# Cross-attention scores in four row strips of TensorE, with two masked versions of q instead of eight

## What was changed

Heads are laid out anew: strip g of 32 partitions holds heads 4g to 4g+3, two per chunk c of kT (the columns of Wq, Wk and bq, bk are reordered on the host). A score matmul contracts over the 32 partitions of one strip and yields two heads of 128 columns, so a tile has eight matmuls of 256 columns in place of four of 512, each group g in a bank of its own (S0, S1, QA, QB). Within a strip only two heads share a chunk, so two masked versions of q do; they are written straight from PSUM with a scale of 0 or 1 and a bias masked likewise. All scores are now issued together, ahead of the router matmuls, and wait for QA and QB to be copied out; the copy of x2T_hi moves behind those two copies on ScalarE. VectorE gets three small operations ahead of the steady part (the parity masks and two masked biases).

```diff
 CW = P // GH
+QR = 2 * HD
 
...
         x1T = sb("x1T", [P, KC, P])
-        qT = sb("qT", [P, KC, P])
-        q_blk = sb("q_blk", [P, HC, KC, P])
+        q_blk = sb("q_blk", [P, 2, KC, P])
         ex = sb("ex", [P, H, P])
...
         U = bank("U")
+        score_banks = (S0, S1, QA, QB)
 
...
                         pe.wait_ge(r3_done, tC)
-                    if n == 1 and tQ is not None:
-                        pe.wait_ge(qk_out, tQ + 1)
+                    if n == 1 and tD is not None:
+                        pe.wait_ge(exp_done[2], tD + 1)
                     for c in range(KC):
...
                         pe.wait_ge(hid_done[0], tC)
-                    if n == 1 and tQ is not None:
-                        pe.wait_ge(v_out, tQ + 1)
+                    if n == 1 and tD is not None:
+                        pe.wait_ge(exp_done[3], tD + 1)
                     for c in range(KC):
...
 
-                def scores(g):
+                def scores():
                     if tB is None:
                         return
-                    if g == 0:
-                        pe.wait_ge(kT_out, tB + 1)
-                        if tC is None:
-                            pe.wait_ge(r1_done, tB + 1)
-                        else:
-                            pe.wait_ge(hidT_out[1], tC + 1)
-                    elif g == 1 and tD is not None:
+                    pe.wait_ge(kT_out, tB + 1)
+                    pe.wait_ge(q_out, tB + 1)
+                    if tC is None:
+                        pe.wait_ge(r1_done, tB + 1)
+                    else:
+                        pe.wait_ge(hidT_out[1], tC + 1)
+                    if tD is not None:
                         pe.wait_ge(r2_done, tD + 1)
-                    elif g >= 2:
-                        pe.wait_ge(exp_done[g - 2], tB + 1)
-                    c, h0 = g * GH // HC, g * GH % HC
-                    if c == 0:
-                        pe.wait_ge(q_spread, HC * tB + h0 + GH)
-                    nc.tensor.matmul((S0, S1)[g % 2][:], kT[:, c], q_blk[:, h0:h0 + GH, c, :],
-                                     start=True, stop=True).then_inc(scores_done[g], 1)
+                    if tP is not None:
+                        pe.wait_ge(qk_out, tP + 1)
+                        pe.wait_ge(v_out, tP + 1)
+                    for c in range(KC):
+                        for g in range(SG):
+                            ins = nc.tensor.matmul(score_banks[g][:, D * c:D * c + D], kT[QR * g:QR * g + QR, c],
+                                                   q_blk[QR * g:QR * g + QR, :, c, :], start=True, stop=True,
+                                                   tile_position=(QR * g, 0))
+                            if c == KC - 1:
+                                ins.then_inc(scores_done[g], 1)
 
...
                     if after(tB, 1):
-                        pe.wait_ge(exp_done[2], tB)
+                        pe.wait_ge(exp_done[0], tB)
                     for c in range(KC):
...
                         pe.wait_ge(v_out, tP)
+                    if tB is not None and after(tB, 1):
+                        pe.wait_ge(exp_done[2], tB)
+                        pe.wait_ge(exp_done[3], tB)
                     for c in range(KC):
...
                     ins.then_inc(x2T_done, 1)
-                scores(0)
-                scores(1)
+                scores()
                 if tD is not None:
...
                     ins.then_inc(router_done, 1)
-                scores(2)
-                scores(3)
                 values(0)
...
                         act.wait_ge(av_done, tB)
-                    nc.scalar.activation(flat(ex[:, GH * g:GH * g + GH]), (S0, S1)[g % 2][:], ACT.Exp,
+                    nc.scalar.activation(flat(ex[:, GH * g:GH * g + GH]), score_banks[g][:], ACT.Exp,
                                          scale=SCALE).then_inc(exp_done[g], 1)
-
-                def spread(h):
-                    if tB is None:
-                        return
-                    act.wait_ge(q_out, tB + 1)
-                    if after(tB, 1):
-                        act.wait_ge(scores_done[SG - 1], tB)
-                    nc.scalar.activation(q_blk[:, h], qT[:], ACT.Identity, scale=h_mask[:, h:h + 1]).then_inc(q_spread, 1)
 
...
                     if after(tB, 1):
-                        act.wait_ge(q_spread, HC * tB)
-                    for c in range(KC):
-                        ins = nc.scalar.activation(qT[:, c], T1[:, P * c:P * c + P], ACT.Identity,
-                                                   bias=bq_sb[:, c:c + 1])
+                        act.wait_ge(scores_done[SG - 1], tB)
+                    for c in range(KC):
+                        for m in range(2):
+                            ins = nc.scalar.activation(q_blk[:, m, c], T1[:, P * c:P * c + P], ACT.Identity,
+                                                       bias=bq_par[:, m, c:c + 1], scale=par[:, m:m + 1])
                     ins.then_inc(q_out, 1)
-                spread(0)
-                spread(1)
-                spread(2)
                 hidden_t(0)
                 hidden_t(1)
-                spread(3)
                 if tB is not None:
...
                     copy(v2[:, :, 0:HD], U[:, D:2 * D].rearrange("p (h d) -> p h d", d=HD)).then_inc(v2_out, 1)
-                spread(4)
-                spread(5)
                 if tD is not None:
...
                     nc.scalar.activation(x2[:], r2[:], ACT.Identity, bias=nmr2[:], scale=rstd2[:]).then_inc(x2_done, 1)
-                spread(6)
-                spread(7)
-                if tD is not None:
-                    act.wait_ge(x2T_done, tD + 1)
-                    copy(flat(x2T_hi[:]), T0[:, 0:D]).then_inc(x2T_hid, 1)
                 if tP is not None:
...
                     copy(v_in[:], QB[:, 0:D]).then_inc(v_out, 1)
+                if tD is not None:
+                    act.wait_ge(x2T_done, tD + 1)
+                    copy(flat(x2T_hi[:]), T0[:, 0:D]).then_inc(x2T_hid, 1)
                 exp(0)
...
             step(*tiles(-3))
+            act.wait_ge(c_bq, 2)
             act.wait_ge(l_cross, 16 * 4)
...
             dve.wait_ge(c_pool, 2)
+            dve.wait_ge(c_mask, 1)
+            nc.vector.tensor_reduce(par[:], h_mask[:].rearrange("p (j q) -> p q j", q=2), AX, ALU.add).then_inc(c_par, 1)
+            dve.wait_ge(c_par, 1)
+            for m in range(2):
+                nc.vector.tensor_scalar(bq_par[:, m], bq_sb[:], par[:, m:m + 1], None, ALU.mult).then_inc(c_bq, 1)
             step(*tiles(-2))
...
 
+    def paired(w):
+
+        return w.reshape(SG, KC, 2, HD, -1).transpose(1, 0, 2, 3, 4).reshape(w.shape)
+
     gu = np.stack([a["gate"], a["up"]]).reshape(2, 2, EH, KC, P, F).transpose(4, 3, 1, 0, 2, 5)
...
         "wqkv": rows(np.concatenate([a["wq"].T, a["wk"].T, a["wv"].T], axis=1)),
-        "wo": rows(a["wo"].T), "wq2": rows(a["wq2"].T), "wk2": rows(a["wk2"].T), "wv2": rows(a["wv2"].T),
-        "wo2": rows(a["wo2"].T), "bq": a["bq"].reshape(KC, P).T, "bk": a["bk"].reshape(KC, P).T,
+        "wo": rows(a["wo"].T), "wq2": rows(paired(a["wq2"]).T), "wk2": rows(paired(a["wk2"]).T), "wv2": rows(a["wv2"].T),
+        "wo2": rows(a["wo2"].T), "bq": paired(a["bq"]).reshape(KC, P).T, "bk": paired(a["bk"]).reshape(KC, P).T,
         "bv": a["bv"].reshape(KC, P).T, "bo": a["bo"], "gamma": a["gamma"], "beta": a["beta"], "rscale": a["rscale"].reshape(1),
...
```

More of the change, by code:

```diff
@@ L123, in decoder_layer @@
         h_mask = sb("h_mask", [P, HC])
+        par = sb("par", [P, 2])
+        bq_par = sb("bq_par", [P, 2, KC])
         iota_i = sb("iota_i", [P, E], I32)
@@ L224, in decoder_layer @@
             "c_zero", "c_ident", "c_pool", "c_iota", "c_v1", "c_ones", "c_low", "c_mask"))
-        c_dve, c_rs, c_gam, c_att, c_top = (sem(n) for n in ("c_dve", "c_rs", "c_gam", "c_att", "c_top"))
+        c_dve, c_rs, c_gam, c_att, c_top, c_par, c_bq = (sem(n) for n in (
+            "c_dve", "c_rs", "c_gam", "c_att", "c_top", "c_par", "c_bq"))
         c_bvw, c_bvwo, c_bo, c_ident_r, c_bo_hi, c_bo_lo = (sem(n) for n in (
@@ L238, in decoder_layer @@
         y_done = sem("y_done")
-        xT_hid, qk_out, v_out, attnT_out, ctxnT_out, x1T_out, q_out, x2T_hid, q_spread = (sem(n) for n in (
-            "xT_hid", "qk_out", "v_out", "attnT_out", "ctxnT_out", "x1T_out", "q_out", "x2T_hid", "q_spread"))
+        xT_hid, qk_out, v_out, attnT_out, ctxnT_out, x1T_out, q_out, x2T_hid = (sem(n) for n in (
+            "xT_hid", "qk_out", "v_out", "attnT_out", "ctxnT_out", "x1T_out", "q_out", "x2T_hid"))
         th_done, upw_done, hidT_out = sems("th_done", 2), sems("upw_done", 2), sems("hidT_out", 2)
```

## The computation

```python
# x: (16, 128, 256), ctx: (16, 128, 256), 16 heads of 16 columns
q = split_heads(x1 @ Wq.T + bq)          # 16 heads of 128 x 16
k = split_heads(ctx @ Wk.T + bk)
v = split_heads(ctx @ Wv.T + bv)
scores = einsum("bhsd,bhtd->bhst", q, k) / sqrt(16)      # 16 matrices of 128 x 128
scores = where(mask, clip(scores, -50, 50), -50)
probs = softmax(scores)
delta = einsum("bhst,bhtd->bhsd", probs, v) @ Wo.T + bo
x2 = layernorm(x1 + layernorm(0.05 * delta) * gamma + beta)
router = softmax(x2 @ router_w)          # top 2 of 8 experts
```

## Where the time went without the edit

| | before |
|---|---|
| time, median of 3 runs | 534.59 us (534.46 to 535.74) |
| span of the profiled execution | 532.7 us |
| VectorE (DVE) busy | 468.6 us, 88% |
| TensorE (PE) busy | 422.3 us, 79% |
| GpSimd (POOL) busy | 374.3 us, 70% |
| ScalarE (ACT) busy | 304.2 us, 57% |
| mean granted TensorE clock | 0.912 of full speed |

### One profiled run, no edit

One profiled execution on the slowest core, in us unless ns is written; L12 is line 12 of the kernel. 1 busy time (PEld: TensorE's weight loads), 2 busy tenths in 40 slices (PEclk: granted clock), 3 DMA queues, 4 the chain that ended last, 5 costly groups with the idle time before them and its releaser, 6 DMA issues. The chain is left out here.

```text
span 532.7 us, 8951 instructions
## 1 busy us (share of the span) xinstructions
PE 422.3 (79%) x2372; PEld 313.2 (59%) x2372; DVE 468.6 (88%) x1018; ACT 304.2 (57%) x776; POOL 374.3 (70%) x336
## 2 busy tenths in 40 slices
PE   3332836998998989897889989698978898989985
PEld 2221515575766758474757667484747575758673
DVE  3999997899899999999999999999999999775462
ACT  3122624475574748575656748485756657667653
POOL 2885977959596968969596969789695969271010
PEclk9665769799798979899999989998999989999999
DMA  6610101010010001000000000010100000010000
GB/s 198 245 41 1 31 1 30 2 30 12 1 31 10 30 10 30 10 30 10 8 31 0 30 10 30 10 30 10 30 10 7 23 1 22 11 30 2 11 10 10
DMA packets 11827, 14.27 MB, mean 27 GB/s; under 512 B 2080, under 2 KB 10656, under 8 KB 11552
## 3 DMA queue, kind: packets, MB, share of 16 engines
q1 hardware_dynamic: 11808, 14.05, 8.3%
HBM read 11.95 MB, written 2.10 MB: 26 GB/s over the span
## 5 line engine op out<-in xcount | busy, mean ns | idle before, releaser
L816 POOL TENSOR_TENSOR qk_pr<-qk 128x512 f32<-128x512 f32 x119 | 158.9, 1361 | 12.5 <-ACT qk L585 12.5
L826 POOL TENSOR_TENSOR av_pr<-p_self,v_dt 128x512 f32<-128x512 f32 x122 | 160.5, 1333 | 0.0
L901 DVE TENSOR_REDUCE s_self<-qk_pr 128x32 f32<-128x512 f32 x128 | 85.0, 672 | 6.5 <-POOL qk_pr L816 3.2
L916 DVE TENSOR_REDUCE av_self<-av_pr 128x32 f32<-128x512 f32 x128 | 84.6, 673 | 1.4 <-POOL av_pr L826 1.2
L942 DVE TENSOR_SCALAR ex<-ex,ex_top 128x512 f32<-128x512 f32 x64 | 64.4, 1024 | 3.1 <-ACT ex L623 3.1
L841 POOL TENSOR_TENSOR rstd<-ve,neg_half 128x1 f32<-128x1 f32 x16 | 8.8, 551 | 82.9 <-DVE nm L1008 82.9
L427 PE MATMUL S<-q_blk,kT 128*128 128x512 f32 x128 | 64.2, 626 | 0.0
L408 PE MATMUL G<-wd_sb,hidT 128*128 128x256 f32 x256 | 58.2, 380 | 0.7 <-ACT hidT L585 0.7
L632 ACT ACTIVATE q_blk<-qT,h_mask 128x256 f32<-128x256 f32 x128 | 57.9, 506 | 0.5
L437 PE MATMUL U<-ex,v 128*17 128x128 f32 x512 | 24.5, 289 | 39.2 <-DVE ex L942 39.2
L408 PEld LDWEIGHTS G<-wd_sb,hidT 128*128 128x128 f32 x256 | 47.4, 190 | 7.3 <-ACT hidT L585 1.5
(11 more groups left out here) (170 smaller groups left out, 1172.9 us busy)
## 6 DMA issues: line engine op xcount, KB each, us to landing
xT_in<-xT_dram SPq DMA_DIRECT2D x16, 128.0 KB, 2.2
x_in<-x_dram SPq DMA_DIRECT2D x16, 128.0 KB, 2.3
ctxT_in<-ctxT_dram SPq DMA_DIRECT2D x16, 128.0 KB, 2.0
wgu_in<-wgu_dram SPq DMA_DIRECT2D x1, 2048.0 KB, 7.4
out_dram<-o_sb SPq DMA_DIRECT2D x16, 128.0 KB, 1.7
wd_sb<-wd_dram SPq DMA_DIRECT2D x1, 1024.0 KB, 9.4
wqkv_in<-wqkv_dram SPq DMA_DIRECT2D x2, 384.0 KB, 3.4
wo_sb<-wo_dram SPq DMA_DIRECT2D x2, 256.0 KB, 3.8
```

What stands on the lines that cost most here:

```text
L816: nc.gpsimd.tensor_tensor(*qk_factors(n), ALU.mult).then_inc(qk_prod, step_count(tQ, n, QK_HELP))
L826: nc.gpsimd.tensor_tensor(*av_factors(n), ALU.mult).then_inc(av_prod, step_count(tA, n, AV_HELP))
L901: nc.vector.tensor_reduce(s_self[:, PH * n:PH * n + PH], qk_pr[:, PH * n:PH * n + PH], AX, ALU.add).then_inc(qk_summed, 1)
L916: nc.vector.tensor_reduce(av_self[:, PH * n:PH * n + PH], av_pr[:, PH * n:PH * n + PH], AX, ALU.add).then_inc(av_summed, 1)
```

## Measured

New time over old: 1.0078, so slower.

| | before | after |
|---|---|---|
| time, median of 14 runs each | 535.20 us (533.54 to 537.76) | 538.94 us (537.24 to 542.85) |
| ratio, with 95% interval | | 1.0078 (1.0057 to 1.0099) |
| span of the profiled execution | 532.7 us | 537.6 us |
| DVE, PE, ACT, POOL busy | 468.6, 422.3, 304.2, 374.3 us | 467.4, 406.0, 263.3, 373.6 us |
| mean granted TensorE clock | 0.912 | 0.842 |

A forecast was written before the change was run, and what follows sets the result against it. VectorE was taken to bound the steady part: nothing gained in the loop, 1 to 1.5 us back at the two ends, about 0.5 us lost at the start, so 0.8 us off 534.6: 533.8 us, 8 times in 10 between 531.5 and 538.5.

The forecast's parts named there:

- VectorE bounds the steady part, so the savings are worth nothing there: Loop: VectorE about 96% busy between 200 and 440 us; savings on ScalarE and TensorE worth nothing by themselves.
- Row strips overlap, the scores take 1.0 to 1.5 us instead of 4: TensorE scores, per tile: if row strips overlap as column strips do, an estimated 1.0 to 1.5 us instead of 4.
- Scores and router come just in time for VectorE: Loop step: scores about 300.7 to 302, first exponential done 302.7, router 302.9; 0.1 to 0.5 us to spare.
- At the two ends 1 to 1.5 us of VectorE's wait for exponentials comes back: Both ends of the kernel: of 3.1 us that VectorE waited for exponentials, 1 to 1.5 us comes back.
- The three small VectorE operations at the start cost 0.5 us: Start of the kernel: three small added VectorE operations cost about 0.5 us.
- the sum: Whole kernel: nothing in the loop, 1 to 1.5 us back at the ends, about 0.5 us cost; 0.8 us off.
- The strongest way to slower, the strips run one after another, 559 us: Loop: scores about 3.8 us in one piece, 1.9 us in each of some 13 tiles; any slowdown over 0.3%: 0.25.

## Looking back

### Why the prediction was wrong: the time that TensorE saved was paid back through its clock

The forecast was 533.8 us; the kernel took 538.94 us.

**The main cause.** The change made the kernel 0.8% slower (538.94 against 535.20 us) because it took work from TensorE just ahead of a stretch in which TensorE has little to do. The granted clock then stood at 0.50 instead of 1.00 when the gate matmuls (the first ones of the experts) of the next step began. These and the matmuls behind them took up to 1.6 times as long (0.63 instead of 0.40 us each) and followed one another every 0.43 instead of 0.23 us. Around the end of the loop the stretch from the last V matmuls to the output projection grew from 4.31 to 6.81 us, and VectorE waited for it. Two opposite interventions show it. With three useless 512-column matmuls (filler) put in every tile between the router and the V matmuls, and nothing of the change undone, the kernel took 533.01 us. With the scores of the kernel before made short by holding kT and q as fp32r, and nothing of the change in it, it took 538.50 us. In the traces the loss lies at the end: from the VectorE instruction attn near 428 us to the end of the execution it is 104.6 us before, 109.3 after, 104.4 with the filler, and 109.2 in the kernel before with short scores.

The Trainium skill, page "TensorE: Matmul & The Clock Gate", section "The HAM clock gate", says that the array's clock is throttled by default and that recent activity releases it, with 1.2 and 2.4 GHz as its two states. The traces here agree: stretches granted at 0.50 with 0.63 us per matmul, stretches at 1.00 with 0.40 us.

**VectorE bounds the steady part, so the savings are worth nothing there: right, and true of losses too.** Between the same instruction (attn) of two steps, at 133.00 and 428.08 us before and at 134.72 and 428.28 us after, the loop took 295.1 and 293.6 us, although the mean clock from 240 to 280 us went from 0.99 to 0.85. Filler for tiles 0 to 11 put the clock of that stretch back to 1.00, and the loop took 293.9 us, no less. In this loop, where TensorE had slack, the low clock cost nothing.

**Row strips overlap, the scores take 1.0 to 1.5 us instead of 4: right.** Two parts of 1.88 and 1.96 us became one of 1.14 us, 3.4 times less, for the same sixteen heads. The Trainium skill, same page, section "Packing small matmuls", gives 3.07 times as measured for four row tiles with K = 32 and N = 512. The trace here shows 3.4, with 256 columns per matmul after and 512 before, and that is what counts for this kernel.

**Scores and router come just in time for VectorE: right in the loop.** In the step looked at, neither the clip of the scores at 303.69 us nor the router maximum at 304.26 us had an idle VectorE before it. This step lies 0.86 us later than the one before the change (the sum r of the experts on VectorE began at 301.64 instead of 300.78 us); with that taken off, the router maximum comes at 303.40 us, where it had come at 303.41. The wait for the router over the whole run is 0.7 us, against 1.3 us before.

**At the two ends 1 to 1.5 us of VectorE's wait for exponentials comes back: wrong.** It was 3.1 us before and is 3.4 us after. This term did not fail by the clock alone, for with filler in every tile the wait is still 3.3 us. Short scores in the old order did bring it back: in the kernel before with nothing changed but the fp32r scores it fell to 0.6 us. In the kernel after, the scores of the first two tiles wait for the copy out of QB: TensorE stood idle for 0.56 and 0.41 us until ScalarE had made it, the scores began at 63.67 and 94.39 us instead of 63.10 and 93.68, and those of the second tile ran at half clock, in 2.1 us instead of 1.14. VectorE then waited 1.16 and 1.45 us for the first exponentials, where it had waited 0.66 and 0.18. So the new order does cost something at the start; no run put the old order back by itself.

How much of the lost time lies at the start is open. The attn near 105 us came 1.3 us late (106.28 instead of 104.98 us), with the clock at 0.50 from 96 to 106 us (0.73 before). With filler in every tile it came at 105.08 us, but with filler for tiles 0 to 11, which is the same at this point, at 107.65 us. By 428 us the kernel after was only 0.2 us behind.

**The three small VectorE operations at the start cost 0.5 us: not seen.** They took 0.16, 0.22 and 0.23 us near 11 us, and the first attn began at 46.44 us against 46.47 before.

**The step that failed** is the sum: nothing in the loop, 1 to 1.5 us back at the two ends, 0.5 us more at the start. It took TensorE's durations as fixed and put the effect of fewer matmuls on the others at nothing. At the end, where VectorE does wait for TensorE, the matmuls took longer at the lower clock, and the clock fell when TensorE had been less busy: 4.7 us more, where the sum had a gain. The trace before had the warning, a clock of 0.66 in the first 60 us (the number after the five engines) and 512-column matmuls of 0.63 us beside others of 0.39:

```profile
0.00:60.00 60.00, 20.32 (x65) 15.93 (x66) 50.47 (x74) 17.25 (x34) 38.52 (x38) 0.66 0.32 108
...
19.50 0.63 PE L358 MATMUL QA<-wqkv_lo,xT_hi 128*128 128x512 f32 x1
...
61.23 0.39 PE L358 MATMUL QA<-wqkv_lo,xT_hi 128*128 128x512 f32 x1
```

With the filler for the last four tiles alone the kernel took 535.36 us, 3.6 us less than the change; with the filler for the first twelve alone, 537.81 us, 1.1 us less, which is within the noise. So nearly all of the loss of 3.7 us is undone by work in the last four tiles.

**The strongest way to slower, the strips run one after another, 559 us: did not happen.** The strips overlapped. The slower outcome came from the scores being fast, a way that the prediction did not name.

### What to carry to other kernels

Before you take work from TensorE, look at what it does next: if an idle stretch follows and then matmuls on which others wait, read the granted clock on both sides of that stretch, and price the matmuls behind it at their pace at 0.50 (here one every 0.43 us instead of every 0.23). Where another engine sets the pace, neither the saving nor the lower clock counts; where TensorE does, at the ramps of a pipeline above all, some filler matmuls in the gap can be worth more than the work that was removed.

### What the runs showed of the hardware that was not expected

- The clock fell in stretches that held no long pause of TensorE, only short ones. In the kernel after, the longest pause of TensorE between 446 and 454 us was 2.21 us, broken up by router and V matmuls, with 2.67 of 4.00 and then 0.83 of 3.50 us busy; from 453.5 us on the clock was 0.50. In the kernel before, with 4.71 of 5.30 and then 0.63 of 2.20 us busy, it stayed at 1.00. In the kernel before with short scores, TensorE was busy for 0.91 of the 2.00 us from 447 us on, with no pause over 1.09 us, and the clock was 0.50 from 449 us on.
- Filler in the gap cost nothing there. Behind the loop its 2.82 us came before V matmuls that waited for clips anyway (0.74 us of idle time were still left before the last of them).
- The kernel with filler in every tile was faster than the kernel before as well (0.9958, 0.9931 to 0.9986). Its loop, from attn at 133.08 to attn at 425.70 us, took 292.6 us against 295.1; the shortest steps of the loop last 29.1 to 29.2 us in every kernel, but three of ten took 0.7 to 1.6 us more before, and one of ten took 0.6 us more with the filler. What lengthens single steps, and so how much of the gain the lighter ScalarE or the clock bring, was not tried and stays open.
